# Attention transposes as 64x64 quarter products over two banks, in a new order within a visit

## The chip, the cores and the metric

One NeuronCore of one Trainium2 chip runs the program. The metric is the device time of one execution in microseconds (us), the median over runs. Engines are named as in the profile: PE (matrix products), PEld (its weight loads), DVE (vector), ACT (scalar), POOL and SP.

## The reference, cut to what matters

```python
h = tok(x, W)                                   # patches of a short Fourier transform, times W: (8, 1024, 64)
h = concatenate([cls_tok, h], axis=1)           # 1 class token + 1024 tokens in each of 8 batches
E = layernorm(h)
Q, K, V = E @ WQ.T, E @ WK.T, E @ WV.T
W = Q @ K.T / 8                                 # scores
M = where(W == 0, 0, tril(ones))                # the row maximum below is over all keys, masked ones too
x_exp = exp(W - max(W, axis=-1)) * M
h = h + (x_exp / (sum(x_exp, axis=-1) + 1e-9)) @ V
h = h + ffn(layernorm(h))                       # 8 experts of three 64x64 layers, softly gated
```

All data are fp32. The class token is carried apart from the 1024 others.

## The kernel before, in words

All engines' programs are written by hand, with semaphores between them; the order in the text is the order on each engine. After the set-up come eight batches of attention, staggered over each other, and then the feed-forward part (from 283 us on, mostly PE), which this change leaves alone but for names.

The 1024 tokens of a batch are 8 tiles of 128 queries. A tile of number t needs its keys 0 to 128(t+1), as t+1 **blocks** of 128x128. The path of tile p through the engines is: `score` (PE, two groups of four 64x64 products with 512 columns each, into `Sp[p % 2]`), `smax` (DVE, L964: copies the 1024 scores out of PSUM into `W4[p % 4]` with the row extreme), `expo_own` and `expo_left` (ACT, L658 and L665: exponentials of the tile's own block and of those left of it), `tri` (POOL, L451: the triangle), `mask` (DVE, L974: product with the mask and the row sum), `p_turn` (PE, L1450: each block transposed), `pt_copy` (ACT, L595: the transposed blocks out of PSUM bank pair `PTB` into `PT`), and `u_group` (PE, L1493: weights times E, for four tiles at once).

A call of `pairs(b, q)` is called a **visit** here: it does tiles 2 to 7 of batch b, tiles 0 and 1 of batch b+1, and, between them, pieces of other work: the products of the patches of batch b+2 or b+3 (`y_piece`, L1360 and L1363, with a small padding product `y_pad`, L1348), the transposes `z_turn` (L1371) of their result, `e_turn_early` (L1399) of the normalized tokens of batch b+1, `e2_turn` (L1509) of those for the feed-forward part, `g_quarters` (L1409, keys' side of the scores), `sr_early` (L1415: scores against the class token, "class numbers"), and `o_group` (L1422: the attention's output times WV). There are five such visits (b = 1 to 5; the first four in a loop of two rounds), a sixth with `layer1` (L1585, feed-forward) in place of the patches, then a last batch in descending tile order, and before all of them `first_batch`, which goes tile by tile.

PE instructions use a part of the 128x128 array: the third column of a PE row, 64*64, 128*64 or 128*128, gives rows and columns in use. Scores, `g_quarters` and `y_pad` are 64*64, patches, `u_group` and `o_group` 128*64, all transposes and the class numbers 128*128. In fp32 a product appears twice in the trace, a transpose through `pe.transpose` once.

Before, `p_turn` puts each block in whole into one of the two banks of `PTB`, in chunks of up to four blocks that take the banks in turn, so that one bank is filled while ACT empties the other; `NCH = 12` chunks a batch are counted by `pt_ready` and `pt_done`. In a visit the order on PE is two scores, then two tiles' `p_turn`, then other work. `g_quarters` writes `PTB` too.

Of the kernel before, what the change touches and what calls it, by code (L numbers as in the profile page):

```python
# [26 lines left out]
D = 64  # L27
# [11 lines left out]
QG = 4  # L39
# [21 lines left out]
def tower(nc, x, cls_tok, tok_W, WQ, WK, WV, Wr, br, W1, b1, g1, be1, m1, v1,  # L61
# [12 lines left out]
    with ctx:  # L74
# [165 lines left out]
            "pool_steps": """const_set const_set const_set const_set ag_z gwp_z bo_z wr_z u0_z pick_made pick_made pick_made c_var c_rstd bn_var bn_m bn_rstd bn_scale bn_ms bn_shift  # L240
# [41 lines left out]
        def chunks(t):  # L282

            if t < QG:
                return [(t, 0, t + 1)]
            return [(QG + 2 * (t - QG), 0, QG), (QG + 2 * (t - QG) + 1, QG, t - QG + 1)]

        NCH = 12

# [16 lines left out]
        def chunks_at(p, down):  # L306

            if not down:
                return chunks(p)
            t = NT - 1 - p  # L310
            if t >= QG:
                return [(2 * p, 0, QG), (2 * p + 1, QG, t - QG + 1)]
            return [(QG + p, 0, t + 1)]

        NMID = 4
# [68 lines left out]
        def _(pool):  # L384
# [5 lines left out]
            pool.memset(cst[:, 8:16], -0.5).then_inc(pool_steps, 1)  # L390
            pool.memset(agT[:, :], 0.0).then_inc(pool_steps, 1)
# [201 lines left out]
        def _(act):  # L593
# [26 lines left out]

            def h_copy(b):
# [8 lines left out]
            def et_copy(b, q, bank=M1):  # L630
                act.wait_ge(et_ready, at(b + 1))
                copy(eT[q][:, :], bank[:, 0:CH]).then_inc(et_done, 1)

            def sr_copy(b, q, place_=PTp[1][:, 384:384 + 2 * NT]):
# [5 lines left out]
            def g_copies(b, q):  # L640
                act.wait_ge(g_ready, at(b + 1))
                copy(G[q][:, 0:CH], PTp[0][:, :]).then_inc(g0_done, 1)
                copy(G[q][:, CH:S], PTp[1][:, :]).then_inc(g1_done, 1)

            def g_copy(b, q, first=False):
                act.wait_ge(g_ready, at(b + 1))
                if first:
                    copy(G[q][:, 0:CH], M1[:, :]).then_inc(g0_done, 1)
                copy(G[q][:, CH:S], PTp[0][:, :]).then_inc(g1_done, 1)
                if not first:  # L650
                    copy(G[q][:, 0:CH], M1[:, :]).then_inc(g0_done, 1)
# [20 lines left out]
            def pt_copy(b, p, down=False):  # L672
                t = tile_of(p, down)
                for i, k0, n in chunks_at(p, down):
                    act.wait_ge(pt_ready, at(NCH * b + i + 1))
                    g, tq = t // QG, t % QG
                    if t in ((QG - 1,) if down else (0, QG)):

                        act.wait_ge(u_ready, at(2 * (b - 1) + g + 1))
                    copy((PTd if down and g else PT[g])[:, k0:k0 + n, 128 * tq:128 * tq + 128],  # L680
                         PTp[i % 2][:, 0:128 * n].rearrange("p (k q) -> p k q", q=128)).then_inc(pt_done, 1)
# [15 lines left out]
            def ln2_sq(b):  # L697
                act.wait_ge(n2_cent, at(b + 1))
                act.wait_ge(e2t_ready, at(b))
                act.activation(e232[:, :, :], xc2[:, :, :], ACT.Square).then_inc(n2_sq, 1)  # L700

# [28 lines left out]
            g_copy(0, 0, first=True)  # L730
# [6 lines left out]
            sr_copy(0, 0)  # L737
# [3 lines left out]
            def pairs(b, q, y_next=True):  # L741
# [9 lines left out]
                pt_copy(b, 2)  # L751
                pt_copy(b, 3)
                expo(b, q, 4)
                et_copy(b + 1, 1 - q, Sp[0])
                expo(b, q, 5)
                class_exp(b, 0)

                g_copies(b + 1, 1 - q)
                ln2_sq(b - 1)
                pt_copy(b, 4)  # L760
                sr_copy(b + 1, 1 - q, M1[:, 0:2 * NT])
                expo(b, q, 6)
                pt_copy(b, 5)
                if y_next:
# [5 lines left out]
                    h_copy(b + 2)  # L770
# [8 lines left out]
                e2t_copy(b - 1, Sp[0] if y_next else M0)  # L779
                if y_next:  # L780
                    ln1_sq(b + 2, q)

            def first_batch():
                for t in range(NT):
                    if t > 0:
                        pt_copy(0, t - 1)
                    if t == 6:
                        sr_copy(1, 1)
                    if t == 4:
                        et_copy(1, 1)  # L790
                    if t == 5:
                        g_copy(1, 1)
                    if t == 7:
# [51 lines left out]
            pt_copy(b, 4, True)  # L845
            pt_copy(b, 5, True)
# [3 lines left out]
            pt_copy(b, 6, True)  # L850
            pt_copy(b, 7, True)
# [35 lines left out]
            def y_copy(b):  # L887
# [8 lines left out]
            copy(E2T[:, NB - 1, :].rearrange("p (i r s) -> p r i s", r=2, s=64),  # L896
                 Sp[1][:, :].rearrange("p (r i s) -> p r i s", r=2, s=64)[:, :, 0:QG, :]).then_inc(e2t_done, 1)
# [8 lines left out]
        def _(dve):  # L906
# [49 lines left out]
            def smax(b, q, p, down=False):  # L956

                dve.wait_ge(s_ready, at(8 * b + p + 1))
                if p < 4:
                    dve.wait_ge(pt_ready, at(NCH * (b - 1) + 2 * p + 6))  # L960
                else:
                    dve.wait_ge(pt_ready, at(NCH * b + (2 * p - 6 if down else p - 3)))
# [101 lines left out]
            def pairs(b, q, y_next=True):  # L1064
# [26 lines left out]
                mask(b, q, 6)  # L1091
                mask(b, q, 7)
# [5 lines left out]
                o_norm(b, 0)  # L1098
# [199 lines left out]
        def _(pe):  # L1298
# [74 lines left out]

            def e_turn(b, q):
# [6 lines left out]
            def g_pair(b, q, late=0):  # L1381
                pe.wait_ge(et_done, at(b + 1))
                pe.wait_ge(pt_done, at(NCH * (b - 1) + 3 + 2 * late))
# [5 lines left out]
            def sr_turn(b, q, late=0):  # L1389
                pe.wait_ge(pt_done, at(NCH * (b - 1) + 4 + 2 * late))  # L1390
# [545 lines left out]
```

## Time and profile before

| | us |
|---|---|
| median of 3 runs (364.65 to 370.37) | 366.17 |
| the profiled execution's own time | 366.24 |
| its span, first to last instruction | 364.5 |
| PE busy, share of the span | 343.4, 94% |
| DVE busy | 262.7, 72% |
| ACT busy | 196.3, 54% |
| POOL busy | 130.9, 36% |
| mean granted clock of PE | 0.992 |

Busy time counts when an engine has an instruction in flight; PE's instructions overlap each other, so that its share says that it is seldom empty, not that it is at its peak. What a piece of PE's work costs is read from the chain of waits, whose pieces follow each other without a gap, or from the distance between the starts of two rows of the timeline.

### The profile page before, as it was taken

How to read it: one execution, taken by the hardware profiler on the slowest of the kernel's cores; microseconds unless marked ns; L12 is line 12 of the kernel's file. 1: busy time of each engine (PE TensorE's matmuls, PEld its weight loads, DVE VectorE, ACT ScalarE, POOL GpSimd, SP SyncE). 2: the span in 40 equal slices, each digit the busy share in tenths (PEclk: the TensorE clock that was granted, in tenths of full speed). 3: DMA queues.
4: the chain of work that ended last, by engine and by line, in shares of the span. 5: the costliest groups of instructions: out<-in, count | busy, mean ns of one | idle time of the engine just before them, and what ended most of it. 6: DMA issues, size and time to landing. Idle time of an engine off the chain costs nothing.

```text
span 364.5 us, 8694 instructions
## 1 busy us (share of the span) xinstructions
PE 343.4 (94%) x3062; PEld 162.9 (45%) x3062; DVE 262.7 (72%) x583; ACT 196.3 (54%) x404; POOL 130.9 (36%) x201
## 2 busy tenths in 40 slices
PE   4889999999999999999999999899999999999984
PEld 3555335445445445445445645544454333333321
DVE  3221967979989978989988989968735566666662
ACT  0224547556756657657558578765854334445310
POOL 7051120634554553563553573545606500000000
PEclk9999999999999999999999999999989999999998
DMA  6999760911901900900000000000000011110012
GB/s 152 213 219 206 147 115 2 214 19 46 189 0 36 196 1 6 215 9 0 2 1 3 0 2 0 3 2 0 3 1 2 2 31 29 32 29 11 22 31 58
DMA packets 28993, 20.47 MB, mean 56 GB/s; under 512 B 12280, under 2 KB 28832, under 8 KB 28960
## 3 DMA queue, kind: packets, MB, share of 16 engines
q1 hardware_dynamic: 28352, 19.91, 27.3%
q8 instruction: 21, 0.34, 0.4%
q10 hardware_dynamic: 608, 0.12, 0.2%
q14 instruction: 12, 0.10, 0.1%
HBM read 17.93 MB, written 2.10 MB: 55 GB/s over the span
## 4 chain that ended last, share of the span: by engine, by line
PE 86%; issue 4%; ACT 3%; DVE 3%; POOL 1%; DMA 1%; SPq 0%; DVEq 0%; POOLq 0%; ACTq 0%
PE Sp L1438 15%; PE PTB L1450 8%; PE MM L1493 8%; PE MM L1723 7%; PE PTB L1701 7%; PE MM L1360 6%; PE Sp L1585 6%; PE MM L1363 5%; PE MM L1422 2%; PE MM L1337 2%; PE MM L1341 2%; PE Sp L1309 2%; PE PTB L1409 1%; PE Sp L1751 1%; PE PTB L1461 1%
## 5 line engine op out<-in xcount | busy, mean ns | idle before, releaser
L1438 PE MATMUL Sp<-eT,G 64*64 64x512 f32 x512 | 63.5, 600 | 0.6 <-issue 0.5
L595 ACT ACTIVATE PT<-PTB 128x512 f32<-128x512 f32 (+3 forms) x88 | 38.7, 485 | 43.5 <-PE PTB L1450 40.7
L451 POOL TENSOR_SCALAR_AFFINE_SELECT EP<-EP 128x128 f32<-128x128 f32 x64 | 24.4, 381 | 97.0 <-ACT EP L658 89.1
L964 DVE TENSOR_SCALAR_CACHE_REDUCE EP<-Sp,sr 128x1024 f32<-128x1024 f32 x32 | 40.3, 1279 | 8.6 <-PE Sp L1438 8.5
L964 DVE TENSOR_SCALAR_CACHE_REDUCE SN<-Sp,sr 128x1024 f32<-128x1024 f32 x32 | 39.9, 1278 | 2.6 <-PE Sp L1438 2.6
L1438 PEld LDWEIGHTS Sp<-eT,G 64*64 64x64 f32 x512 | 17.4, 132 | 32.2 <-issue 31.6
L1493 PE MATMUL MM<-PT,e 128*64 128x512 f32 (+3 forms) x168 | 30.1, 494 | 0.0
L974 DVE SCALAR_TENSOR_TENSOR SN<-SN,EP 128x384 f32<-128x384 f32 (+7 forms) x32 | 27.4, 855 | 3.8 <-ACT EP L665 2.6
L1258 DVE SCALAR_TENSOR_TENSOR EP<-PTB,negc,PTd 128x512 f32<-128x512 f32 x28 | 19.7, 747 | 13.6 <-PE PTB L1701 13.6
L1585 PE MATMUL Sp<-E2T,W1f 64*64 64x512 f32 x224 | 29.5, 622 | 0.0
L665 ACT ACTIVATE EP<-SN,negm 128x256 f32<-128x256 f32 (+6 forms) x31 | 23.3, 752 | 0.0
L974 DVE SCALAR_TENSOR_TENSOR EP<-EP 128x128 f32<-128x128 f32 (+7 forms) x32 | 21.9, 685 | 1.2 <-ACT EP L665 1.0
L1450 PEld LDWEIGHTS PTB<-ident,SN 128*128 128x128 f32 x146 | 15.6, 141 | 13.1 <-issue 9.9
L1450 PE MATMUL PTB<-ident,SN 128*128 128x128 f32 x146 | 20.5, 280 | 0.6 <-ACT PTd L595 0.6
L1493 PEld LDWEIGHTS MM<-PT,e 128*64 128x64 f32 x168 | 14.0, 136 | 15.5 <-issue 13.3
L1450 PEld LDWEIGHTS PTB<-ident,EP 128*128 128x128 f32 x106 | 11.4, 142 | 12.5 <-issue 9.1
L1450 PE MATMUL PTB<-ident,EP 128*128 128x128 f32 x106 | 16.1, 282 | 0.8 <-ACT PTd L595 0.7
L665 ACT ACTIVATE EP<-EP,negm 128x128 f32<-128x128 f32 (+6 forms) x25 | 16.6, 666 | 0.0
L658 ACT ACTIVATE EP<-SN,negm 128x128 f32<-128x128 f32 x32 | 12.8, 401 | 6.7 <-DVE SN L964 5.0
L481 POOL TENSOR_TENSOR st<-st,cst 128x8 f32<-128x8 f32 x7 | 15.9, 2275 | 1.3 <-POOL st L478 1.3
L595 ACT ACTIVATE Z<-MM 128x512 f32<-128x512 f32 x11 | 6.6, 597 | 17.2 <-PE MM L1723 12.3
L595 ACT ACTIVATE UT<-MM 128x512 f32<-128x512 f32 x12 | 7.2, 596 | 15.1 <-PE MM L1723 12.9
(340 smaller groups left out, 673.9 us busy)
## 6 DMA issues: line engine op xcount, KB each, us to landing
XW<-in_x_dram SPq DMA_DIRECT2D x6, 1024.0 KB, 10.6
X<-in_x_dram SPq DMA_DIRECT2D x6, 1024.0 KB, 9.4
out_dram<-xc SPq DMA_DIRECT2D x8, 256.0 KB, 2.6
XW<-in_x_dram SPq DMA_DIRECT2D x2, 576.0 KB, 7.7
X<-in_x_dram SPq DMA_DIRECT2D x2, 576.0 KB, 14.2
XW<-in_x_dram SPq DMA_DIRECT2D x2, 448.0 KB, 11.6
X<-in_x_dram SPq DMA_DIRECT2D x2, 448.0 KB, 13.9
EP<-in_L_tok_W_dram SPq DMA_DIRECT2D x2, 144.0 KB, 2.9
```

The lines of the kernel that those rows point to most:

```text
L451: pool.affine_select(out=blk_, in_=blk_, compare_op=ALU.is_ge, fill=0.0, base=0, pattern=[[-1, 128]], channel_multiplier=1).then_inc(tri_d ...
L595: return act.activation(dst, src, ACT.Copy)
L665: act.activation(EP[:, p % 2, 0:n], W4[p % 4][:, 0:n], ACT.Exp, bias=negm[q][:, t:t + 1], scale=-1.0).then_inc(left_done, 1)
L964: dve.tensor_scalar(W4[p % 4], Sp[p % 2][:, :], -SCALE, sr[q][:, place(t), 0:1], ALU.mult, ALU.min, accum_out=negm[q][:, t:t + 1]).then_in ...
L974: dve.scalar_tensor_tensor(out=W4[p % 4][:, 0:n], in0=W4[p % 4][:, 0:n], scalar=0.0, in1=EP[:, p % 2, 0:n], op0=ALU.not_equal, op1=ALU.mul ...
L1360: pe.matmul(M0[64 * c:64 * c + 64, :], Wef[:, n, 0, :], X[q][:, :, n, vs], start=(n == 0), stop=False, skip_group_check=True)
L1438: ins = pe.matmul(Sp[p % 2][64 * s:64 * s + 64, CH * c:CH * c + CH], G[q][rows, 128 * t + 64 * s:128 * t + 64 * s + 64], eT[q][rows, :], **ON)
L1450: ins = pe.transpose(PTp[i % 2][:, 128 * k:128 * k + 128], W4[p % 4][:, 128 * (k0 + k):128 * (k0 + k) + 128], ident[:, :])
L1493: ins = pe.matmul(M1[half, q0:CH], e32[q][:, place(k), :], PT[g][:, k, q0:CH], start=(k < 2), stop=(k >= nk - 2), skip_group_check=True)
L1585: ins = pe.matmul(l1_bank(n)[64 * s:64 * s + 64, CH * c:CH * c + CH], W1f[rows, 128 * p + 64 * s:128 * p + 64 * s + 64], E2T[rows, b, :], ...
L1701: ins = pe.matmul(l2_bank(b, p)[c][half:half + 64, :], W2f[rows, p, :], h1[b % 4][rows, c, p, :], **ON)
L1723: ins = pe.matmul(yP[b // (NB - 1)][h][64 * c:64 * c + 64, :], Wof[rows, 2 * j + c, :], t2[b % 2][2 * j + c][rows, :], start=(j == 0), sto ...
```

## The change

- Every transpose in the visits (`p_turn`, `e_turn_early`, `z_turn_both`, `e2_turn_both`) becomes `by_quarters`: for each block four 64x64 products with the identity, the data as weights; the upper and the lower 64 rows go to different banks of a pair. `by_quarters` itself is not new: the feed-forward part uses it before, in L1732. The transposes of the first batch's E and Z and a few in the sixth and last batch stay as they were.
- So a tile now lies in both banks of `PTB` at once, and one ACT copy (`two_banks`) takes all of it out. A tile's `p_turn` waits until the tile before it has been copied out. In the sixth visit and the last batch two small tiles stand side by side (`first=`) and their copies wait for both (`joined=1`).
- The order on PE is tile, two scores, tile in place of two scores, two tiles; in the second half tile 6, one score, `z_turn_both`, the other score, tile 7.
- `sr_early` (class numbers) is done `by_halves` (two products of 64 columns), ahead of `g_quarters`; `g_quarters` goes to `Sp[1]`, and the score of tile 7 waits for its copies.
- `y_pad` takes 128 rows; the upper half of its weights is set to zero once, by POOL.
- On DVE `o_norm(b, 0)` goes ahead of the mask of tile 7. On ACT, `sr_copy` and `g_copies` come ahead of the copy of tile 4, which comes ahead of `ln2_sq`. A `keep_up` product of 512 columns in the last batch goes.

```diff
+            def by_quarters(banks, col, low, high):
+                for c in range(2):
+                    for r in range(2):
+                        rows = slice(64 * r, 64 * r + 64)
+                        ins = pe.matmul(banks[r][64 * c:64 * c + 64, col:col + 64], (low, high)[c][rows, :], ident[rows, rows], **ON)
...
             def sr_early(b, q):
+                pe.wait_ge(et_done, at(b + 1))
                 pe.wait_ge(ot_done, at(2 * (b - 1)))
                 for i in range(QG):
-                    ins = pe.matmul(M1[:, 4 * i:4 * i + 4], eT[q][:, 128 * i:128 * i + 128], agT[:, :], **ON)
+                    ins = by_halves(M1, 4 * i, eT[q][:, 128 * i:128 * i + 128], agT[:, :])
...
+            def p_turn(b, p, down=False, first=0):
+                pe.wait_ge(p_done, at(8 * b + p + 1))
+                pe.wait_ge(pt_done, at(NT * b + p - (1 if first else 0)))
+                pe.sem_inc(passed_pe)
+                for k in range(tile_of(p, down) + 1):
+                    lo = 128 * k
+                    ins = by_quarters(PTp, 64 * (first + k), W4[p % 4][:, lo:lo + 64], W4[p % 4][:, lo + 64:lo + 128])
+                ins.then_inc(pt_ready, 1)
...
+            def pt_copy(b, p, down=False, first=0, joined=0):
+                t = tile_of(p, down)
+                g, tq = t // QG, t % QG
+                act.wait_ge(pt_ready, at(NT * b + p + 1 + joined))
...
+                copy((PTd if down and g else PT[g])[:, 0:t + 1, 128 * tq:128 * tq + 128].rearrange("p k (r q) -> p r k q", r=2),
+                     two_banks(PTB, NT)[:, :, first:first + t + 1, :]).then_inc(pt_done, 1)
...
             def y_pad(q):
-                    ins = pe.matmul(M0[64 * c:64 * c + 64, CH - 32:CH], Wef[64:128, 4, 1, :], X[q][64:128, 15, 3, 32 * c:32 * c + 32],
+                    ins = pe.matmul(M0[64 * c:64 * c + 64, CH - 32:CH], Wef[:, 4, 1, :], X[q][:, 15, 3, 32 * c:32 * c + 32],
```

PE in the middle of the fifth visit, from tiles 2 and 3 on. L1450 (before) and L1384 (after) are transposes, `SN` and `EP` hold the tiles of `W4`, L1399 is `e_turn_early`, L1409 and L1430 `g_quarters`, L1415 and the `agT` row of L1444 the class numbers, L1438 and L1460 scores. Before:

```order
L1450 MATMUL PTB<-ident,SN 128x128 x7
L1399 MATMUL Sp<-ident,e_0 128x128 x4
L1422 MATMUL MM<-WVT,UT 64x64 x8
L1363 MATMUL MM<-X,Wef 64x480 x4
L1409 MATMUL PTB<-eT,A 64x512 x4
L1438 MATMUL Sp<-eT,G 64x512 x8
L1450 MATMUL PTB<-ident,EP 128x128 x5
L1415 MATMUL MM<-agT,eT 128x4 x4
L1450 MATMUL PTB<-ident,EP 128x128 x6
```

and in the changed program, from tile 3 on:

```order
L1384 MATMUL PTB<-ident,SN 64x64 x16
L1384 MATMUL Sp<-ident,e_0 64x64 x16
L1444 MATMUL MM<-WVT,UT 64x64 x8
L1368 MATMUL MM<-X,Wef 64x480 x4
L1444 MATMUL MM<-agT,eT 64x4 x8
L1430 MATMUL Sp<-eT,A 64x512 x4
L1384 MATMUL PTB<-ident,EP 64x64 x20
L1460 MATMUL Sp<-eT,G 64x512 x8
L1384 MATMUL PTB<-ident,EP 64x64 x24
```

Tile 4 (20 products) has moved ahead of the scores of tiles 6 and 7, the class numbers ahead of `g_quarters`.

PE at the end of the same visit, from `o_group(b, 0)` on. Before:

```order
L1422 MATMUL MM<-WVT,U 64x64 x8
L1438 MATMUL Sp<-eT,G 64x512 x8
L1450 MATMUL PTB<-ident,SN 128x128 x7
L1371 MATMUL MM<-ident,Z 128x128 x4
L1450 MATMUL PTB<-ident,SN 128x128 x8
L1509 MATMUL Sp<-ident,e 128x128 x4
```

and in the changed program:

```order
L1444 MATMUL MM<-WVT,U 64x64 x8
L1384 MATMUL PTB<-ident,SN 64x64 x28
L1460 MATMUL Sp<-eT,G 64x512 x4
L1384 MATMUL MM<-ident,Z 64x64 x16
L1460 MATMUL Sp<-eT,G 64x512 x4
L1384 MATMUL PTB<-ident,SN 64x64 x32
L1384 MATMUL Sp<-ident,e 64x64 x16
```

Tile 6 (28 products) now stands ahead of the score of the next batch's tile 0, and only three pieces stand between that score and `e2_turn`.

DVE at the same place, from the mask of tile 6 on (L974 and L976 masks, L1004 and L1006 `o_norm`, L964 and L966 `smax`, L1022 and L1024 `ln2_e`, on which `e2_turn` waits). Before:

```order
L974 SCALAR_TENSOR_TENSOR SN,rsum<-SN,EP 128x896
L974 SCALAR_TENSOR_TENSOR SN,rsum<-SN,EP 128x1024
L953 TENSOR_REDUCE r0min<-sr 128x1
L964 TENSOR_SCALAR EP,negm<-Sp,sr 128x1024
L1022 TENSOR_TENSOR e<-xc,st 128x2x4x64
L964 TENSOR_SCALAR EP,negm<-Sp,sr 128x1024
L1004 TENSOR_TENSOR ot<-MM,pz 128x256
```

and in the changed program:

```order
L976 SCALAR_TENSOR_TENSOR SN,rsum<-SN,EP 128x896
L1006 TENSOR_TENSOR ot<-MM,pz 128x256
L976 SCALAR_TENSOR_TENSOR SN,rsum<-SN,EP 128x1024
L958 TENSOR_REDUCE r0min<-sr 128x1
L966 TENSOR_SCALAR EP,negm<-Sp,sr 128x1024
L1024 TENSOR_TENSOR e<-xc,st 128x2x4x64
L966 TENSOR_SCALAR EP,negm<-Sp,sr 128x1024
```

`o_norm` has moved ahead of the mask of tile 7; the rest keeps its order.

## Rows read from the trace of the kernel before

**Rows 1.** The page: span, and each engine's busy time.

```profile
span 364.5 us, 8694 instructions
PE 343.4 (94%) x3062; PEld 162.9 (45%) x3062; DVE 262.7 (72%) x583; ACT 196.3 (54%) x404; POOL 130.9 (36%) x201
```

**Rows 2.** Chain that ended last, fourth visit: start us, length us, what.

```profile
151.12 1.88 PE Sp L1438 x16
...
153.48 2.94 PE MM L1493 x14
156.42 1.72 PE MM L1360 x8
...
161.38 0.61 PE MM L1422 x16
161.99 1.61 PE MM L1363 x8
163.60 1.02 PE PTB L1409 x8
164.62 1.72 PE Sp L1438 x16
...
167.04 0.79 PE MM L1415 x8
...
168.54 1.22 PE MM L1493 x6
...
171.37 0.23 PE MM L1348 x4
...
175.02 0.44 PE MM L1371 x4
175.46 1.02 PE PTB L1450 x8
...
176.91 1.87 PE MM L1360 x8
```

**Rows 3.** The same chain in the feed-forward part: quarter products before the change.

```profile
287.46 0.46 PE Sp L1732 x32
```

**Rows 4.** Timeline of PE: start us, us, line, out<-in, rows*columns, operand, count.

```profile
280.86 1.04 PE L1871 MATMUL MM<-t2c,Wof 64*64 64x8 f32 x15
```

**Rows 5.** Timeline of DVE in the fourth visit; in brackets idle time before, and its releaser.

```profile
159.35 1.28 DVE L964 TENSOR_SCALAR_CACHE_REDUCE EP<-Sp,sr 128x1024 f32<-128x1024 f32 x1 [0.60 <-PE Sp L1438]
...
162.04 0.42 DVE L1004 TENSOR_TENSOR ot<-MM,pz 128x256 f32<-128x256 f32 x1 [0.19 <-PE MM L1422]
...
165.70 0.95 DVE L974 SCALAR_TENSOR_TENSOR EP<-EP 128x768 f32<-128x768 f32 x1
...
170.27 1.08 DVE L974 SCALAR_TENSOR_TENSOR SN<-SN,EP 128x896 f32<-128x896 f32 x1
...
174.62 0.99 DVE L1022 TENSOR_TENSOR e<-xc,st 128x512 f32<-128x512 f32 x1
```

**Rows 6.** Timeline of PE: the pairs of scores that feed those DVE rows.

```profile
158.07 1.95 PE L1438 MATMUL Sp<-eT,G 64*64 64x512 f32 x16
...
172.15 1.95 PE L1438 MATMUL Sp<-eT,G 64*64 64x512 f32 x16
```

**Rows 7.** Timeline of ACT: copies of tiles 4 and 7; a two-bank copy.

```profile
166.96 0.77 ACT L595 ACTIVATE PT<-PTB 128x512 f32<-128x512 f32 x2 [0.51 <-PE PTB L1450]
...
176.38 1.08 ACT L595 ACTIVATE PT<-PTB 128x512 f32<-128x512 f32 x2
...
287.99 0.60 ACT L595 ACTIVATE E2T<-Sp 128x512 f32<-128x512 f32 x1 [2.63 <-PE Sp L1732]
```

**Rows 8.** Chain again, where the sixth visit gives way to the last batch.

```profile
235.13 0.59 ACT PTd L595
...
235.86 1.01 PE PTB L1450 x7
```

More of the change, by code:

```diff
@@ L1091, in pairs @@
                 mask(b, q, 6)
+                if y_next:
+                    o_norm(b, 0)
                 mask(b, q, 7)
@@ L1097, in pairs @@
                 smax(b + 1, 1 - q, 1, not y_next)
-                o_norm(b, 0)
+                if not y_next:
+                    o_norm(b, 0)
                 mask(b + 1, 1 - q, 0, not y_next)
@@ L1654, in pairs @@
-                score(b + 1, 1 - q, 0, not y_next)
-                score(b + 1, 1 - q, 1, not y_next)
-                if not y_next:
-                    pe.wait_ge(h1_done, 4)
-                p_turn(b, 6, paired=True)
-                if y_next:
-                    z_turn(b + 2)
-                else:
-                    o_group(b, 0)
-                p_turn(b, 7, paired=True)
-                if not y_next:
-                    pe.wait_ge(dve_steps, nth("bn_bo", 2))
-                e2_turn(b - 1, Sp[0] if y_next else M0, paired=y_next)
+                score(b, q, 7, g_read=True)
@@ L1667, in pairs @@
+                p_turn(b, 5)
+                u_group(b, q, 0)
+                y_piece(b + 2, q, 6)
+                y_piece(b + 2, q, 7)
+                o_group(b, 0)
+                p_turn(b, 6)
+                score(b + 1, 1 - q, 0)
+                z_turn_both(b + 2)
+                score(b + 1, 1 - q, 1)
+                p_turn(b, 7)
+                e2_turn_both(b - 1)
                 if y_more:
@@ L1669, in pairs, with pairs_layer1 @@
                     y_piece(b + 3, 1 - q, 1)
-                elif y_next:
+                else:
                     bias_rows()
-                if y_next:
-                    pe.wait_ge(e2t_done, at(b))
+                pe.wait_ge(e2t_done, at(b))
+            def pairs_layer1(b, q):
+                p_turn(b, 0)
+                score(b, q, 2)
+                score(b, q, 3)
+                p_turn(b, 1)
+                u_group(b - 1, 1 - q, 1)
+                layer1(0, NT * b + 2)
+                score(b, q, 4)
+                score(b, q, 5)
+                pe.wait_ge(h1_done, 2)
+                p_turn(b, 2)
+                p_turn(b, 3, first=3)
+                e_turn_early(b + 1, 1 - q)
+                o_group(b - 1, 1)
+                pe.wait_ge(pt_done, NT * b + 4)
+                keep_up(PTp[0], 256)
+                sr_early(b + 1, 1 - q)
+                g_quarters(b + 1, 1 - q)
+                p_turn(b, 4)
+                score(b, q, 6)
+                score(b, q, 7, g_read=True)
+                p_turn(b, 5)
+                u_group(b, q, 0)
+                layer1(1, NT * b + 6)
+                score(b + 1, 1 - q, 0, True)
+                score(b + 1, 1 - q, 1, True)
+                pe.wait_ge(h1_done, 4)
+                p_turn(b, 6)
+                o_group(b, 0)
+                p_turn(b, 7)
+                pe.wait_ge(dve_steps, nth("bn_bo", 2))
+                e2_turn(b - 1, M0)
             first_batch()
@@ L1725, in layer3 @@
                 ins.then_inc(l3_ready, 1)
-            def by_quarters(banks, col, low, high):
-                for c in range(2):
-                    for r in range(2):
-                        rows = slice(64 * r, 64 * r + 64)
-                        ins = pe.matmul(banks[r][64 * c:64 * c + 64, col:col + 64], (low, high)[c][rows, :], ident[rows, rows], **ON)
-                return ins
             def turn_out(b):
```

266 lines of the change are left out of this document (114 added, 152 removed).

## The prediction, made before the changed kernel was run

> **What bounds the kernel now.** The page comes first: PE is busy for 94% of the span, DVE for 72%, ACT for 54% [rows 1]. A busy share does not say that an engine bounds, so the next view is the chain of work that ended last, in one of the five visits. There the chain never leaves PE: its pieces run from 151.12 to 176.91 + 1.87 = 178.78, a visit of 27.66 us, all of them PE's, one behind the other [rows 2]. So a visit is worth what its PE pieces are worth, as long as nobody else comes late. Then the timeline of DVE in the same visit: it waits 0.60 us for PE's scores before tile 4, and once for the attention output [rows 5]. So DVE follows PE with little to spare, and it is where a faster PE must wait.
>
> What the pieces cost shows a second thing. A pair of scores costs 1.72 us behind `g_quarters`, which uses the array in the same 64*64 shape, and 1.88 behind the patches, which are 128*64. The patches cost 1.72 behind `u_group` (their own shape) and 1.87 behind transposes (128*128) [rows 2]. A change of shape costs 0.15 to 0.16 us.
>
> **The change, part by part, for one visit.**
>
> Shape changes. Before, the visit goes through 64*64, 128*128, 128*64 and back three times, with a fourth round in which `y_pad` adds two: 14 changes. After, transposes and scores are both 64*64, and patches, `u_group`, `o_group`, class numbers and `y_pad` 128*64: four rounds of two, 8 changes. Six fewer, 6 x 0.155 = 0.93 us less.
>
> Blocks. 36 blocks of tiles and 12 of `e_turn_early`, `z_turn` and `e2_turn`, 48 in all. A block costs 0.44 / 4 = 0.11 us now (`z_turn`) [rows 2]. By quarters it costs 0.46 / 4 = 0.115, from the one row in which the kernel already does it, 32 products for 4 blocks between pieces of the same shape [rows 3]. So 48 x 0.005 = 0.24 more. A bound from above is the nearest row in which products of one 64*64 place follow each other: 15 in 1.04 us, 0.07 each, 8 products or 0.56 a block [rows 4]. I take 0.115, since that row is the same operation.
>
> The Trainium skill, "TensorE: Matmul & The Clock Gate", section "Wait — 56ns, not 53.3ns?", says that products never start closer than about 25 ns, however small they are. By that rule a block of 8 products would take about 0.2 us, an estimate, and the visit would get 48 x 0.085 = 4.1 us longer instead of 0.24. The row has 32 products in 0.46 us, 14 ns apart, so here the trace disagrees.
>
> Class numbers. 0.79 us before. By halves their price is in no row: `o_group` has the same number of products in the same two halves with more columns and takes 0.61, of which 0.15 is a shape change, so 0.46; from above 0.79, no gain. I take 0.46: 0.33 less.
>
> The wait inside tile 7's turn: 1.02 for 8 blocks that cost 0.88 [rows 2], 0.14 for the bank; with the score between it goes. `y_pad`'s own products, 0.23 with a shape change, stay at about 0.1. Sum: -0.93 + 0.24 - 0.33 - 0.14 = -1.16 us, and PE's work in a visit falls to 26.5.
>
> **What comes late then.** PE does not get all of this, for two waits on DVE that it did not have.
>
> The first is tile 6. From the first product of the scores of tile 4 to its turn, PE now has scores 1.72, tile 3 0.46, `e_turn_early` 0.46, `o_group` 0.61, patches 1.61, class numbers 0.46, `g_quarters` 1.02, tile 4 0.58, scores 1.72, tile 5 0.69, `u_group` 1.22, patches 1.61, pad 0.12, `o_group` 0.46 and a shape change 0.15: 12.89 us (pieces from [rows 2], tiles at 0.115 a block). DVE needs 159.35 - 158.07 = 1.28 from the same product to its copy of tile 4 [rows 5, 6], and 170.27 + 1.08 - 159.35 = 12.00 from there to the end of tile 6's mask [rows 5]; of this 0.19 was a wait for `o_group`, which now ends about as the copy of tile 5 does. 13.1 against 12.9, and some hundredths to hand over: PE waits about 0.25. Behind it on PE stand the scores of the next batch's tile 0, for which DVE itself waits.
>
> The second is `e2_turn`. From the first product of tile 0's scores it follows after 0.86 + 0.46 + 0.86 + 0.92 = 3.10 us. It needs `ln2_e`, which DVE ended at 174.62 + 0.99 = 175.61, 3.46 after the scores began at 172.15 [rows 5, 6], since the copy of tile 0 stands ahead of it. With the handover PE waits about 0.4. Before, the score of tile 1 and tile 6 stood between too, so nothing waited. `o_norm` ahead of the mask of tile 7 costs nothing: that mask is wanted by tile 7 only, over 3 us later.
>
> So 26.5 + 0.25 + 0.4 = 27.15: 0.5 us less a visit, not 1.16.
>
> Copies and waits costed at nothing. One copy now takes a whole tile, and the next turn waits for it. A copy from two banks of 128x512 takes 0.60 like any other, and tile 7 takes 1.08 in two [rows 7]. Two tiles always have at least 1.7 us of scores between them, so the copy fits. The tightest is tile 4's, which on ACT stands behind the copies of G: if those come late, tile 5 waits, by up to about 0.3. The mask of tile 5 ends at 166.65 [rows 5], about when PE comes to it. The zero of `Wef` on POOL and the longer pad are set and paid during the loads of the set-up.
>
> Outside the five visits. The first batch loses four shape changes in its plain steps and 0.3 on its class numbers, gains two changes where E is turned in the old way, and pays 36 x 0.005: about -0.3. In the sixth visit DVE, not PE, sets the pace, so the last of the five gains passes on only in part, about 0.2. At the start of the last batch the turn of its second tile now waits for a copy of 8 blocks (1.08 [rows 7]) where it waited for one of 4 (0.59 [rows 8]): +0.5, which the shape changes and the reordered score after it give back. I count 0 there.
>
> Sum: 4 x 0.5 + 0.2 + 0.3 = 2.5 us. The profiled execution took 366.24, the median is 366.17; so 363.7.
>
> **The rivals.**
>
> *Full gain.* DVE's own waits shrink with PE's pieces (its 0.60 and the later 0.19 are such waits) and neither new wait shows: 5 x 1.16 + 0.3 = 6.1, 360.1. For it: slack differs from visit to visit. Against it: from tile 4 on, DVE's 12 us hold only one wait for PE. Chance 0.18, 0.04 of it beyond 2%.
>
> *Given back.* The class numbers cost 0.79 as before (5 x 0.33 = 1.7), tile 5 waits for tile 4's copy (5 x 0.3 = 1.5), and the last batch keeps its 0.5: 363.7 + 3.7 = 367.4. For it: one tile at a time in `PTB`. Against: 1.7 us between turns. Chance 0.22.
>
> *Quarter products cost more among waits than they do in the feed-forward part*, at the 48 blocks of a visit. PE's new waits take up the first 0.65 us a visit (0.014 a block); 2% slower needs 9.8 us over the forecast, 0.04 a block over 240 blocks. So it decides from about 0.17 us a block: 373.5. At the 0.56 of [rows 4] it would be some 100 us. Against it is the row of the same operation. Chance 0.07. By the rule of the Trainium skill, "TensorE: Matmul & The Clock Gate", same section, the time would be about 381, an estimate; its chance lies within the 0.07.
>
> **How the numbers follow.** Forecast (361.8 to 365.8) 0.53, full gain 0.18, given back 0.22, dearer quarters 0.07. The range reaches over most of the second and third: 359.8 to 368.5. Two per cent is 7.3 us, about what a measurement of this kernel can tell from no change (its three runs lie 5.7 apart): faster 0.04, within 0.89, slower 0.07.
>
> **What would show it.** A visit of 27.1 to 27.2 between the first products of two visits; scores at 1.72 behind a tile; 0.46 for four blocks and for the class numbers; PE waiting about 0.25 us before tile 6 for DVE's mask and 0.4 before `e2_turn` for `ln2_e`. The forecast is wrong if these waits are absent, if PE waits for ACT's copies before tiles 5 or 7, or if a block costs more than 0.13.

## The result and the profile after

The changed kernel takes 383.51 us (median; 380.44 to 385.56) where the kernel before took 366.77 in the same runs: a ratio of 1.0453, with a 95% interval of 1.0413 to 1.0493. The prediction was 363.7, with a range to 368.5. The profiled execution took 380.44 us. Its page, span, PE's busy time, PE in 40 slices, the granted clock, and one queue of the DMA table:

```profile
span 378.5 us, 13632 instructions
PE 344.7 (91%) x5580; PEld 174.9 (46%) x5580; DVE 262.1 (69%) x583; ACT 195.5 (52%) x372; POOL 132.8 (35%) x202
PE   4889999999998399999999998879999999999985
PEclk9999999999999779999999999999989999999998
q8 instruction: 46, 0.75, 0.9%
```

The same lines of the page of before that stand in no group yet:

```profile
PE   4889999999999999999999999899999999999984
PEclk9999999999999999999999999999989999999998
q8 instruction: 21, 0.34, 0.4%
```

PE is busy for 344.7 us where it was 343.4 [rows 1], so the work itself hardly grew. But the program has half as many instructions again, the queue that brings instructions carries 46 packets of 16 KB and not 21, and there is a hole in PE's line, at slice 14, with a lower clock behind it.

The place is found by the starts of the scores of tiles 2 and 3, one pair a visit, in the timelines of PE. Before: 67.54, 95.19, 123.41, 151.06, 178.89, 206.63. After: 67.84, 95.60, 130.21, 163.41, 191.15, 218.72. The first visit takes 27.76 us (27.65 before), the fourth and fifth 27.74 and 27.57 (27.83 and 27.74). Two visits hold nearly all of the loss: 34.61 where it was 28.22, and 33.20 where it was 27.65. Near the border between them PE jumps back to the start of its loop; the trace has the branch at 126.02. Timeline of PE there (start us, us, line, what, count; in brackets idle time before), after:

```profile
121.34 1.07 PE L1365 MATMUL MM<-X,Wef 128*64 128x512 f32 x3
125.91 1.54 PE L1365 MATMUL MM<-X,Wef 128*64 128x512 f32 x5 [3.49 <-issue]
129.96 0.49 PE L1384 MATMUL PTB<-ident,EP 64*64 64x64 f32 x8 [2.52 <-issue]
130.21 1.08 PE L1460 MATMUL Sp<-eT,G 64*64 64x512 f32 x1
132.69 2.84 PE L1460 MATMUL Sp<-eT,G 64*64 64x512 f32 x12 [1.40 <-issue]
```

and before:

```profile
120.97 1.94 PE L1360 MATMUL MM<-X,Wef 128*64 128x512 f32 x8
123.41 1.95 PE L1438 MATMUL Sp<-eT,G 64*64 64x512 f32 x16 [0.50 <-issue]
```

PE stands still for 7.41 us and waits for nothing that the profile shows ("issue"). The first hole (3.49) comes ahead of the jump, in the middle of the patches that end the loop's body; the second (2.52) lies at the jump, ahead of the turn of tile 0 with which the body begins; the third (1.40) follows among the scores. Two more such holes, of 0.91 us in the next visit and 1.85 in the sixth, each lie inside one run of quarter products. Windows after (us; us long, then the busy us of PE, PEld, DVE, ACT and POOL; granted clock, DMA share and GB/s at the end):

```profile
122.00:126.00 4.00, 0.51 (x3) 0.10 (x4) 2.86 (x7) 1.61 (x5) 1.41 (x4) 1.00 1.12 219
126.00:130.00 4.00, 1.48 (x9) 0.30 (x10) 0.00 (x0) 0.00 (x0) 1.43 (x1) 0.65 0.27 52
130.00:134.00 4.00, 2.60 (x17) 1.18 (x21) 0.00 (x0) 0.28 (x1) 0.00 (x0) 0.50 0.02 4
134.00:138.00 4.00, 4.00 (x33) 1.68 (x27) 2.59 (x4) 1.14 (x4) 0.29 (x1) 0.57 0.01 4
138.00:142.00 4.00, 4.00 (x38) 1.70 (x38) 2.90 (x9) 1.32 (x3) 2.44 (x4) 1.00 0.00 0
```

DVE and ACT go idle behind PE, so nobody else is the cause. The first hole falls into a load of X (219 GB/s). After it, from 127.24 on, PE gets the lower of its clock's two levels (0.50, 1.2 of 2.4 GHz), and keeps it until 137.5, long after it is busy again. PE's busy 2.60 and 4.00 us at 0.50 and 0.57 would be 1.30 and 2.28 at full clock: some 3 us lost, an estimate. (Of the 1.48 in the window before, 1.20 lie ahead of 127.2.) The holes, 7.41 + 0.91 + 1.85 = 10.2, and these 3 make some 13 of the 14.0 us that the span grew.

The theory, called CODE in what follows: the loop's body has become too long for PE to keep, so the jump back makes it load its program again. Counted in the trace from one jump to the next, the body has 968 records of PE and its weight loads (waits and other rows of its sequencer included) before, and 2343 after, since a block turned by four quarter products is 16 records (each product two, each with its weights) where a transpose was 2. The rival, PRICE: quarter products and the new waits cost the time, wherever the code stands.

### The profile page after: what moved, and what is told of

It reads as the page before. It is cut to its first block, busy times and chain, and to the rows that moved or that the text cites. A ratio compares the mean times of both kernels' runs of the same rounds, so it can differ in the third digit from the quotient of the medians.

```text
span 378.5 us, 13632 instructions
## 1 busy us (share of the span) xinstructions
PE 344.7 (91%) x5580; PEld 174.9 (46%) x5580; DVE 262.1 (69%) x583; ACT 195.5 (52%) x372; POOL 132.8 (35%) x202
## 4 chain that ended last, share of the span: by engine, by line
PE 81%; issue 8%; DVE 4%; ACT 3%; POOL 1%; DMA 1%; SPq 0%; DVEq 0%; POOLq 0%; ACTq 0%
PE Sp L1460 13%; PE PTB L1384 8%; PE MM L1493 7%; PE MM L1750 6%; PE PTB L1728 6%; PE MM L1365 6%; PE Sp L1591 6%; PE MM L1368 5%; PE MM L1444 3%; PE Sp L1384 2%; PE MM L1342 2%; PE MM L1346 2%; PE Sp L1314 2%; PE Sp L1430 1%; DVE EP L966 1%
## 5 line engine op out<-in xcount | busy, mean ns | idle before, releaser
L1460 PE MATMUL Sp<-eT,G 64*64 64x512 f32 x512 | 67.2, 612 | 1.4 <-issue 1.4
L443 POOL TENSOR_SCALAR_AFFINE_SELECT EP<-EP 128x128 f32<-128x128 f32 x64 | 26.6, 415 | 107.3 <-ACT EP L656 107.3
L587 ACT ACTIVATE PT<-PTB 128x128 f32<-128x128 f32 (+7 forms) x60 | 37.6, 632 | 45.1 <-PE PTB L1384 45.0
L966 DVE TENSOR_SCALAR_CACHE_REDUCE EP<-Sp,sr 128x1024 f32<-128x1024 f32 x32 | 40.3, 1279 | 11.0 <-PE Sp L1460 10.9
L966 DVE TENSOR_SCALAR_CACHE_REDUCE SN<-Sp,sr 128x1024 f32<-128x1024 f32 x32 | 40.1, 1279 | 11.0 <-PE Sp L1460 11.0
L1384 PEld LDWEIGHTS PTB<-ident,SN 64*64 64x64 f32 x1344 | 24.5, 135 | 16.6 <-issue 16.1
L1384 PEld LDWEIGHTS PTB<-ident,EP 64*64 64x64 f32 x960 | 20.0, 136 | 22.7 <-issue 22.5
L976 DVE SCALAR_TENSOR_TENSOR SN<-SN,EP 128x384 f32<-128x384 f32 (+7 forms) x32 | 27.3, 853 | 1.8 <-POOL EP L443 1.0
L1384 PE MATMUL PTB<-ident,SN 64*64 64x64 f32 x1344 | 26.3, 220 | 1.3 <-issue 1.3
L1384 PE MATMUL PTB<-ident,EP 64*64 64x64 f32 x960 | 21.5, 223 | 4.6 <-issue 2.5
L1460 PEld LDWEIGHTS Sp<-eT,G 64*64 64x64 f32 x512 | 16.5, 136 | 19.2 <-issue 19.0
L976 DVE SCALAR_TENSOR_TENSOR EP<-EP 128x128 f32<-128x128 f32 (+7 forms) x32 | 22.3, 696 | 2.0 <-ACT EP L663 1.3
L473 POOL TENSOR_TENSOR st<-st,cst 128x8 f32<-128x8 f32 x7 | 16.8, 2396 | 1.3 <-POOL st L470 1.3
L1365 PE MATMUL MM<-X,Wef 128*64 128x512 f32 x48 | 12.1, 601 | 4.3 <-issue 3.5
```

What stands on the lines that cost most here:

```text
L443: pool.affine_select(out=blk_, in_=blk_, compare_op=ALU.is_ge, fill=0.0, base=0, pattern=[[-1, 128]], channel_multiplier=1).then_inc(tri_d ...
L587: return act.activation(dst, src, ACT.Copy)
L966: dve.tensor_scalar(W4[p % 4], Sp[p % 2][:, :], -SCALE, sr[q][:, place(t), 0:1], ALU.mult, ALU.min, accum_out=negm[q][:, t:t + 1]).then_in ...
L976: dve.scalar_tensor_tensor(out=W4[p % 4][:, 0:n], in0=W4[p % 4][:, 0:n], scalar=0.0, in1=EP[:, p % 2, 0:n], op0=ALU.not_equal, op1=ALU.mul ...
L1365: pe.matmul(M0[64 * c:64 * c + 64, :], Wef[:, n, 0, :], X[q][:, :, n, vs], start=(n == 0), stop=False, skip_group_check=True)
L1384: ins = pe.matmul(banks[r][64 * c:64 * c + 64, col:col + 64], (low, high)[c][rows, :], ident[rows, rows], **ON)
```

## The experiments

**Both loops written out.** The four visits as straight code, in either kernel:

```diff
-            with pe.Fori(0, NB // 2 - 2) as j:
+            for j in range(NB // 2 - 2):
                 pairs(2 * j + 1, 1)
                 pairs(2 * j + 2, 0)
```

> The kernel after with one edit: TensorE's loop over the first four visits is written out (a Python loop over j in place of Fori), so no jump back stands between the second and the third visit; what is computed and its order stay. Theory CODE: the loop's body has grown from 954 to about 2345 records of TensorE and its weight loads, more than TensorE keeps of its program, so at the jump back it waits for its own instructions (issue gaps of 3.49, 2.49 and 1.40 us, 7.4 in all), after which the granted clock falls and the next visit takes 30.9 us instead of 27.7. Expects about 383.5 - 7.4 - 2.3 = 374 us (372 to 376), no issue gap over 1 us between visits two and three, and visits of 27.6 to 27.8. Theory PRICE: the quarter products and the new waits cost the time wherever the code stands. Expects 383 (381 to 385).

> The control: the kernel before with the same one edit, TensorE's loop of four visits written out. Both theories: the loop body of before was not loaded a second time (no instruction packet between 113.7 and 181.8 us), and its jump back cost 0.5 us, so 366.8 - 0.5 = 366.3 (365 to 367.5), and about four instruction packets more than 21. If writing out alone gained 5 us or more, the gain of the other kernel would not speak for CODE.

Measured: 374.13 for after (ratio to before 1.0173, 1.0118 to 1.0228), 366.05 for before (1.0001, 0.9959 to 1.0043). So 9.4 us of the changed kernel's time hang on how its code is laid out, which PRICE can't explain; writing out gives the kernel before nothing. But one part of the expectation missed: no hole of over 1 us was to remain, and one did, inside the load of X. Written-out kernel after, timeline of PE and a window:

```profile
122.60 1.02 PE L1460 MATMUL Sp<-eT,G 64*64 64x512 f32 x2
125.56 1.87 PE L1460 MATMUL Sp<-eT,G 64*64 64x512 f32 x11 [1.94 <-issue]
```

```profile
123.60:126.00 2.40, 0.46 (x5) 0.28 (x8) 0.69 (x1) 0.50 (x3) 1.08 (x2) 1.00 1.09 197
126.00:130.00 4.00, 4.00 (x34) 1.99 (x28) 2.58 (x4) 1.25 (x4) 1.05 (x2) 0.57 0.12 24
```

That visit took 32.51 us (122.60 to 155.11), the others 27.5 to 27.6. So a jump isn't needed: PE can run out of straight code too, as it did in the hole of 3.49 ahead of the jump.

**How long a body is kept.** Three kernels with the loop left in. Two make blocks by two products of the whole block, 64 columns each:

```diff
+                for r in range(2):
+                    ins = pe.matmul(banks[r][:, col:col + 64], block, ident[:, 64 * r:64 * r + 64], **ON)
```

> The kernel after, loop kept, with one edit: each 128x128 block of a tile's turn is made by two products of the whole block with 64 columns of the identity (one for each bank) in place of four quarter products. The loop's body falls from about 2345 to 1770 records. CODE: a body of this size is kept, the jump back costs 0.5 us and not 7.4, and the second round needs no instruction packets; but the turns cost more (a change of shape of 0.155 at each of up to five more places of a visit, and a block between 0.115 and 0.2 us), so the total is left open, 372 to 388. PRICE: the jump back keeps its gaps, since they have nothing to do with size; the total then is 383 plus what the turns cost more.

> The kernel after, loop kept, with the same edit at the other twelve blocks of a visit alone (E, Z and the second E): body about 2345 - 192 = 2150 records. CODE, if TensorE keeps 2048 instructions as the Trainium skill has it ('Runtime: NRT & Kernel Launch', section 'Instruction fetch mechanics'): still too large, so the jump back keeps its gaps of 5 to 7.4 us and the total stays at 380 to 386. PRICE: 12 of 48 dear quarter blocks are gone, so up to a quarter of the 17 us of loss, 379 to 384, with gaps at the jump back that follow no size.

> The kernel before with 56 small products more in each visit (64x64 with 64 columns, on tile 0, overwritten by its turn): nothing of its result is changed, and the loop's body grows from 954 to about 1402 records of TensorE. SIZE: if 1402 no longer fits, the second round loads code packets again (between 113.7 and 181.8 us there were none) and the jump back shows gaps of 2 us or more; if it fits, there are none and the jump back stays at 0.5 us. A body of 1770 was loaded again, one of 954 was not. The products themselves cost 56 x 0.03 to 0.07 us a visit, so 375 to 390 with all of it.

Bodies counted in the trace, gaps by the jump back, and code packets in the second round; the kernels before and after and one from further below stand beside them:

| kernel | body, records | gaps by the jump, us | code packets in round two |
|---|---|---|---|
| before | 968 | 0.50 | 0 |
| 64-row transposes (last experiment) | 1187 | 0.50 | 0 |
| before with 56 small products a visit | 1418 | 0.51 | 1 |
| tiles by whole products | 1763 | 3.69 | 9 |
| E, Z and second E by whole products | 2147 | 5.77, 1.69 | 12 |
| after | 2343 | 3.49 (ahead of it), 2.52, 1.40 | 11 |

The queue rows of the second round's window, after and the padded kernel before:

```profile
q8 instruction: 11, 0.18, 1.3%
```

```profile
q8 instruction: 1, 0.02, 0.1%
```

In these six bodies the size decides: up to 1418 records the body stays, from 1763 on it is loaded again, and nothing between the two was run. PRICE, by which gaps follow no size, falls. My guess for the 1763 missed: I had it kept. The Trainium skill, "Runtime: NRT & Kernel Launch", section "Instruction fetch mechanics", says that TensorE holds 2048 instructions, refilled in blocks of 256, and that a taken jump whose target lies outside the current window of two blocks forces a fetch before work goes on. The trace agrees with the stall and the blocks (in the kernel before 220 to 267 records lie between the first seven code packets); but bodies of 968 to 1418 records, more than two blocks, stayed, and one of 1763 was loaded again, so neither figure can be taken as the size of a loop that stays. The same section calls the cost of going from block to block in straight code mostly hidden; in the written-out kernel it was not, 1.94 us beside a load of X and 1.50 in the sixth visit without one.

The totals were 466.62, 396.45 and 392.50 us (ratios 1.2741, 1.2655 to 1.2827, and 1.0810, 1.0747 to 1.0873; the third is one run). They show prices, not code: whole products cost 3.71 us for 8 blocks in the chain (the padded kernel's small products, below it, 29 ns a record), so the 372 to 388 for the tiles and the 380 to 386 for the twelve blocks were far off.

```profile
153.94 3.71 PE PTB L1382 x32
```

```profile
137.31 2.69 PE PTB L1453 x93
```

**The load of X moved.** It now waits, from the fifth batch on, for the second turn of E too (the loop on SP that issues these loads is written out for it, here and in the next pair):

```diff
                 sp.wait_ge(y_ready, at(b - 1))
+                if b > 4:
+                    sp.wait_ge(e2t_ready, b - 4)
```

> The kernel after with TensorE's loop written out, as in the first experiment (374.1 us), and with one more edit: each load of a batch of X from the fifth on starts only when the second turn of E of the same visit is done, 5 us later than before, so that the densest stretch of products of a visit (tile 6, Z, tile 7, second E, some 500 records in 5 us) no longer runs while the load fills the DMA engines. Theory BURST: the stall that is left in the third visit (1.94 us at 123.6 and a lower granted clock behind it, that visit 32.5 us and not 27.5) comes from a code packet that stood behind the load. Expects that visit at 27.5 to 27.8 and 374.1 - 4.7 = 369.4 us (368 to 371.5). Rival DENSE: the code comes too slowly there with or without a load; the stall stays within 1 us of its size, 373 to 375.

> The kernel after, its loop kept, with the later load of X alone. JUMP (what the first experiments leave of CODE): the jump back makes TensorE load its program again, block by block, whether or not a load runs; the gaps at the jump back fall from 7.4 us, if at all, to about three blocks at 2.3 us, the time from a packet's start to the next product elsewhere (227.2 to 229.76 us), so 5 to 7 us, and the total 380 to 384. BURST alone (the jump costs nothing by itself, only the load beside it): gaps under 1.5 us, 373 to 375.

Measured: 373.49 with the loop written out (1.0139, 1.0032 to 1.0246), 383.79 with it kept (1.0503, 1.0429 to 1.0577). By its total the first is DENSE's; but the hole at 123 is gone, and three others stand in its place (2.24, 1.32 and 1.19 us), each inside a load at its new time or at its very end. In the second the jump's gaps grew to 9.12 and 1.94, and JUMP's 5 to 7 missed (of its terms, 227.2 to 229.76 is 2.6 us and not 2.3). Windows of that kernel, loop kept:

```profile
125.00:128.00 3.00, 0.00 (x0) 0.00 (x0) 0.28 (x1) 0.00 (x0) 1.84 (x2) 0.65 1.12 207
128.00:131.00 3.00, 0.00 (x0) 0.00 (x0) 0.00 (x0) 0.00 (x0) 0.00 (x0) 0.50 1.12 217
```

PE does nothing for six us while the load runs at full rate. In the trace of that kernel the jump is at 123.09, just after the load began (122.9). No code packet starts between 121 and 129, while 1.36 MB of the load's 2.1 move; the next starts at 129.2, 6.1 us after the jump. In the kernel after, where that load was nearly over (128.0), it started 0.93 us after the jump (126.02, 126.95). So a code packet queues behind a load, and moving the load only moves the damage.

**The load of X divided.** Four quarters, each at its own point of PE's progress:

```diff
+                pieces = 4 if b >= 4 else 1
+                for i in range(pieces):
+                    if i == 1 and b > 4:
+                        sp.wait_ge(e2t_ready, b - 4)
+                    if i > 1:
+                        sp.wait_ge(s_ready, 8 * (b - 3) + 2 * i)
```

> The kernel after with TensorE's loop written out (374.1 us), and with each load of X from the fourth on cut into four, each quarter issued at its own point of TensorE's progress (patches done; second turn of E done; scores of tile 3 and of tile 5 of the next visit), so that no queue of 10 us stands ahead of a code packet. BURST: the stalls of the written-out kernels (1.94 us at 123.6; with the later load 2.24, 1.32 and 1.19 us at other places, all inside a load) come from code packets behind a long load. Expects none over 0.8 us in the first five visits, those at 27.5 to 27.7 us, and 374.1 - 4.7 = 369.4 us (368 to 371). DENSE (code comes too slowly by itself): stalls stay, 373 to 375.

> The kernel after, its loop kept, with the load of X cut into four alone. JUMP with BURST (a jump back to code that is no longer held costs one code packet after the other; each that stands behind a load costs its rest too): gaps at the jump back of 4 to 6 us in place of 7.4 (and of 11.1 with the later load), total 378 to 382, still 2% slower than with the loop written out. JUMP without BURST: 7.4 and 383.5. BURST without JUMP: under 1.5 us and 370.

Measured: 369.62 written out (1.0094, 1.0051 to 1.0136), 379.93 with the loop (1.0401, 1.0325 to 1.0477), both totals inside what BURST and JUMP with BURST gave. With the loop, the hole ahead of the jump is gone. The gaps at the jump and behind it are 4.67 + 1.39 = 6.06, just over the 4 to 6 expected and more than the 2.52 + 1.40 of the kernel after: a quarter of the load begins beside the jump (122.50), and the code packet starts 1.9 us later (124.41). Written out, the hole of 1.94 is gone and the largest in the five visits is 0.80, but two of them take 28.3 us and not 27.5 to 27.7. So two parts of the loss are the jump back, worth 379.93 - 369.62 = 10.3 us with its clock, and code behind loads, 374.13 - 369.62 = 4.5 written out and 383.51 - 379.93 = 3.6 with the loop.

A third part is neither. In the sixth visit a hole of 1.5 to 2.1 us stays in all six kernels with quarter products throughout, with the loop or without, the load moved or divided. No load runs there: in the kernel after, the DMA engines move one code packet of 16 KB between 217 and 231 us and nothing else. It starts at 227.17, in the midst of quarter products:

```profile
227.38 0.53 PE L1384 MATMUL Sp<-ident,e 64*64 64x64 f32 x19
229.76 0.45 PE L1384 MATMUL Sp<-ident,e 64*64 64x64 f32 x13 [1.85 <-issue]
```

Here DENSE, the rival of BURST in the last two pairs of runs, is right: in a dense run of small products the code comes too late with no load beside it.

**The two small parts alone.** The kernel before with class numbers by halves behind the patches, and `y_pad` over 128 rows:

```diff
-                    ins = pe.matmul(M1[:, 4 * i:4 * i + 4], eT[q][:, 128 * i:128 * i + 128], agT[:, :], **ON)
+                    ins = by_halves(M1, 4 * i, eT[q][:, 128 * i:128 * i + 128], agT[:, :])
...
+                sr_early(b + 1, 1 - q)
                 g_quarters(b + 1, 1 - q)
```

> The kernel before with two small parts of the change alone: the class numbers by halves, moved behind the patches 4 and 5 where the shape of the array is theirs, and y_pad with 128 rows. The transposes stay as they were, and so does the length of the loop. By the prediction's terms: 0.79 to 0.46, 0.33 less, and two changes of shape and 0.1 less at y_pad, 0.4; 0.7 a visit, of which VectorE (0.60 us of waiting before tile 4) lets some pass: 5 x 0.3 to 5 x 0.7, so 362.7 to 364.7. Rival (these parts were no gain in after either): 366 to 367.

Measured: 366.32 (0.9998, 0.9956 to 1.0039). No gain, as the rival had it, and the trace says where it went (timeline of PE, tile 4's turn):

```profile
138.45 0.77 PE L1452 MATMUL PTB<-ident,EP 128*128 128x128 f32 x5
139.79 0.87 PE L1452 MATMUL PTB<-ident,EP 128*128 128x128 f32 x6 [0.58 <-ACT PT L596]
```

The class numbers had stood between these two, and their 0.79 us had covered ACT's copy. Moved away, they leave PE waiting 0.58 in every visit. In the full change two scores stand there instead.

**The early turn of E.** The written-out kernel with divided loads, and the scores of tiles 4 and 5 ahead of tiles 2 and 3 (in the sixth visit, not shown, the turn of E by whole transposes again):

```diff
-                p_turn(b, 2)
                 score(b, q, 4)
                 score(b, q, 5)
-                p_turn(b, 3)
+                p_turn(b, 2)
+                p_turn(b, 3, first=3)
                 e_turn_early(b + 1, 1 - q)
```

> The kernel of u_split with two edits more. In the visits with patches the scores of tiles 4 and 5 stand ahead of the turns of tiles 2 and 3, which are made together in the two banks; so the early turn of E, which waits for VectorE's copy of tile 4, comes 0.35 us later after those scores (it waits 0.32 us a visit in the written-out kernel, a wait that the prediction did not have). In the sixth visit that turn is made by four whole transposes again, 56 records less where TensorE ran out of code for 1.50 us. If the wait is what is behind, visits of 27.2 to 27.3 in place of 27.53, and 1.6 + 1.5 = 3 us less than u_split. Rival: VectorE sets the pace and the wait moves on to the next one (second turn of E, tile 6): visits of 27.5, and 0 to 1.5 us less.

Measured: 366.01 (0.9977, 0.9941 to 1.0012), 3.6 less than the run beside it; undisturbed visits took 27.18 to 27.21. The wait was real and didn't move on. About 1.6 of the 3.6 are that wait's (5 x 0.32). The hole of 2.04 us in the sixth visit, where the whole transposes are fewer records, is gone, and explains most of the rest; a wait of 0.52 that stands near its place is for ACT's copy of E, not for code.

**The change with short code.** By now the question was whether anything but the program's length was wrong. A block can be turned by two transposes of 64 rows, one for each bank: 4 records and not 16. Loop, order, banks, copies and loads stay those of the changed kernel.

```diff
+                for r in range(2):
+                    rows = slice(64 * r, 64 * r + 64)
+                    ins = pe.transpose(banks[r][:, col:col + 64], block[rows], ident[rows, rows])
```

> The kernel after, its loop kept and its loads as they were, with one edit: each 128x128 block is turned by two transposes of 64 rows and 128 columns, one for each bank, in place of four quarter products. A block is then 4 records and not 16, and the loop's body falls from 2343 to about 1190, which lies under the 1418 that was kept. Order, banks, copies and waits stay those of after. CODE: no gap over 0.5 us at the jump back, no stall in the sixth visit. Visits then go by the price of the new blocks: if the shape 64*128 counts as a change beside the scores' 64*64, the visit gets four rounds of up to three changes, some 0.6 to 0.9 us more than the 27.5 of the written-out kernel, 368 to 371; if not, 27.3 to 27.6 and 364.5 to 367. If the rest of the change (order, banks, one copy a tile) costs time by itself, 370 or more with visits over 28.

> The same with the scores of tiles 4 and 5 ahead of the turns of tiles 2 and 3, as in the joined kernel, whose visits took 27.2 us where the program came in time. If the early turn of E no longer waits, 0.3 us a visit less than the run beside it: 363 to 365.5 where the shape is no change, 366.5 to 369.5 where it is. Rival: the wait moves on to the next one, and both runs of this call take the same time within 0.5 us.

Measured: 362.47 (0.9866, 0.9828 to 0.9904) and 360.44 (0.9808, 0.9771 to 0.9844). Both beat the kernel before, by 1.3 and 1.9%, and the second takes 2.0 us less than the first, as its first theory had it, though both totals came below their bounds. The page of the first:

```profile
span 360.3 us, 9408 instructions
PE 330.2 (92%) x3468; PEld 150.3 (42%) x3468; DVE 262.8 (73%) x583; ACT 195.3 (54%) x372; POOL 132.0 (37%) x202
PEclk9999999999999999999999999999989999999998
q8 instruction: 23, 0.38, 0.4%
```

and its timeline of PE, fourth visit:

```profile
156.05 1.95 PE L1467 MATMUL Sp<-eT,G 64*64 64x512 f32 x16
157.93 0.46 PE L1383 MATMUL PTB<-ident,SN 64*128 64x64 f32 x8
158.65 0.46 PE L1383 MATMUL Sp<-ident,e 64*128 64x64 f32 x8 [0.26 <-DVE EP L966]
...
172.25 0.71 PE L1383 MATMUL PTB<-ident,SN 64*128 64x64 f32 x16
173.60 0.46 PE L1383 MATMUL Sp<-ident,e 64*128 64x64 f32 x8 [0.64 <-DVE e L1024]
```

The pair of scores at 156.05 takes 1.88 to the next piece, not 1.72: the shape 64*128 counts as a change after all, and the time came out low for another reason. Eight blocks take about 0.7 us, 0.09 a block where quarters took 0.115, and the sixth visit with the last batch takes 52.99 us where before took 54.12 (from the scores at 203.51 and 206.63 to the piece at 256.50 and 260.75). Visits of 27.15 to 27.45, apart from the one with the jump (27.76), and no hole for want of code in them but the jump's 0.50. Of the 4.2 us by which the span is shorter than before, 1.0 lie ahead of the first visit (its scores start at 66.54, before at 67.54), 2.1 in the five visits and 1.1 behind them.

## Why the prediction was wrong, step by step

**The step that failed is the one on blocks**: "48 x 0.005 = 0.24 more", four quarter products for one transpose priced by their duration alone. The duration held (0.58 for the 5 blocks of tile 4, 0.12 each). What it left out is that each product is also instructions to bring in: the body grew from 968 to 2343 records, and no term stood for the jump back, for code packets behind loads of X, for code that comes late in a dense run, or for the clock after a stall. The holes cost 10.2 us and the clock some 3, where the whole forecast gain was 2.5. The order of instructions that lay open beforehand showed x4 become x16; the trace of before showed 21 code packets, and none in the loop's second round. Both were there to be read.

**Shape changes** held where they can be read. Written-out kernel after, fifth visit, timeline of PE:

```profile
189.79 1.90 PE L1460 MATMUL Sp<-eT,G 64*64 64x512 f32 x16
191.51 0.64 PE L1384 MATMUL PTB<-ident,SN 64*64 64x64 f32 x32
192.29 0.69 PE L1384 MATMUL Sp<-ident,e 64*64 64x64 f32 x32
...
195.04 0.58 PE L1444 MATMUL MM<-agT,eT 128*64 128x4 f32 x16
195.56 1.09 PE L1430 MATMUL Sp<-eT,A 64*64 64x512 f32 x8
196.47 0.76 PE L1384 MATMUL PTB<-ident,EP 64*64 64x64 f32 x40
197.05 1.99 PE L1460 MATMUL Sp<-eT,G 64*64 64x512 f32 x16
...
202.49 0.67 PE L1444 MATMUL MM<-WVT,U 128*64 128x64 f32 x16
203.09 1.04 PE L1384 MATMUL PTB<-ident,SN 64*64 64x64 f32 x56
203.95 1.05 PE L1460 MATMUL Sp<-eT,G 64*64 64x512 f32 x8
...
206.13 1.12 PE L1384 MATMUL PTB<-ident,SN 64*64 64x64 f32 x64
207.53 0.69 PE L1384 MATMUL Sp<-ident,e 64*64 64x64 f32 x32 [0.27 <-DVE e L1024]
```

Scores to the next piece take 1.72 (189.79 to 191.51) as forecast.

**Class numbers** came to 0.52 (195.04 to 195.56), not 0.46.

**The wait of `e2_turn`** was forecast at 0.4. Eight blocks at 0.115 from 206.13 end at 207.05, and it starts at 207.53: 0.48, for `ln2_e`, as said (the 0.27 in brackets counts from the modelled end of the row before).

**The wait before tile 6**, 0.25, did not come: from `o_group` to tile 6 PE takes 0.60 (202.49 to 203.09), what `o_group` costs with a change of shape (0.61 [rows 2]). By the prediction's own sign, a wait that is absent, this step failed too.

**A wait was missed.** `e_turn_early` writes over the scores of tile 4 and must wait for DVE's copy of them; before, two tiles' turns stood between, and I moved one away without asking who had needed the time. Four blocks at 0.46 from 191.51 end at 191.97, and it starts at 192.29: 0.32 a visit. (The kernel with 64-row transposes names the releaser, DVE's L966.) So an undisturbed visit is 27.53 (182.67 to 210.20), not 27.15, and PE's own work in it 27.53 - 0.48 - 0.32 = 26.73, not 26.5. With this wait gone a visit took 27.18; that this lies so near 27.15 is luck, as the order is another and the terms differ.

**The first and last batch.** The first visit's scores start at 67.84 after and 67.45 written out, against 67.54: the forecast 0.3 is not to be seen. The 0 for sixth visit and last batch was wrong in the change as it stands, by the 1.85 us hole; with short code that stretch gains 1.1.

**The rivals.** "Given back" and "full gain" share the blind spot. The rival of dearer quarters lay on the right side (373.5 from 0.17 us a block), but by a cause that the trace refutes: the blocks cost 0.12. The Trainium skill's floor of about 25 ns between products ("TensorE: Matmul & The Clock Gate", section "Wait — 56ns, not 53.3ns?") gave some 381, nearly the time that came, by luck; the trace still disagrees with it as the reason, with 40 records of products in 0.58 us (196.47 to 197.05).

## What to carry to other kernels

Price an edit in instructions as well as in time: count what it adds to a loop's body on its engine, and look in the trace of before whether the second round loaded code. Here two transposes in place of four products took the whole kernel from 383.51 to 362.47 us at nearly the same duration a block, and a load issued in four pieces gave back some 4 where PE was short of code beside it. When a piece is moved, ask which wait it had been covering: the class numbers had covered 0.58 us, a tile's turn 0.32.

## What the runs showed of the hardware that was not expected

- A loop body of 1418 records of TensorE stayed (one code packet in its second round), one of 1763 was loaded again.
- Code arrives late: from the start of a code packet to TensorE's next product the holes of the changed kernel show 2.3 to 3.0 us (packet at 122.9, next product at 125.91; packet at 130.4, next at 132.69), also with no load beside it (packet at 227.17, next product at 229.76). Behind a load of two times 1 MB the packet itself started up to 6.1 us after the jump, with the load nearly over 0.93.
- The stall by the jump is paid twice: in 126 to 138 us of the changed kernel the granted clock is 0.50 to 0.65, also while the engine is busy again (4.00 of the 4 us from 134 to 138).
- One 128x128 block in float32 costs 0.46 us by two products over the whole array, 0.115 by four quarter products, and 0.09 by two transposes of 64 rows.
